# VectorE's chain waits placed ahead of the instruction that needs them, and value rows chosen in pairs of token tiles

## The chip, the cores and the metric

The kernel runs on one core of one Trainium2 chip. The metric is the device time of one execution in microseconds. TensorE, VectorE, ScalarE, GpSimd (POOL) and SyncE (SP) each run their own in-order queue of instructions, written out by hand, and meet only through semaphores.

## The reference, cut to what matters

The input x is (4, 512, 128): four batches of 512 tokens with 128 channels. Two layers run over it, each of an attention part and a feed-forward part, and each part is added to x and layer-normed:

```python
x = _layernorm(x + _L0_attn_ref(x, ...))   # softmax attention, 16 heads of 8, q and k rms-normed
x = _layernorm(x + _L0_ffn_ref(x, ...))    # 8 heads of 64, causal, with experts
x = _layernorm(x + _L1_attn_ref(x, ...))   # gated linear attention scan, gate, norm
x = _layernorm(x + _L1_ffn_ref(x, ...))    # 8 experts of 512, top 2 of 8
```

In the second part each head of each token picks one of eight value experts, and one of eight output experts:

```python
gates = sigmoid((x @ w_gate)...)                       # b h n e
gm = one_hot(argmax(gates), 8) * gates
values = einsum('bhne,ehdk,bnd->bhnk', gm, value_experts, x)
out = einsum('bhij,bhjk->bhik', softmax(causal(q k)), values)
out = einsum('bhne,ehkd,bhnk->bhnd', gm, output_experts, out).sum(heads)
```

In the fourth part every expert is computed for all tokens, and `einsum('bse,ebsd->bsd', routed, expert_out)` adds them with their weights.

## The kernel before, in words

The 512 tokens of a batch are four tiles of 128 tokens (T = 4). Each of the four parts is a stage of its own: `l0`, `ffn`, `gla`, `moe`. A stage is a generator for each engine; every `yield` ends a unit. Stages of class A (l0, gla) use the PSUM banks A0 to A2, those of class B (ffn, moe) the banks B3 to B7. `two_by_two` runs a stage of class A on one batch beside a stage of class B on another: `side_by_side` takes units from the two generators in the order of `unit_order`, which comes from the fixed table UNIT_TIMES and is the same for all engines. The order of instructions in each queue is thus fixed when the program is built. The pairs are: l0 of batch 0 alone; l0 of batch 1 beside ffn of batch 0; gla 0 beside ffn 1; gla 1 beside moe 0; l0 of batch 2 beside moe 1; the same three again for batches 2 and 3; moe of batch 3 alone.

On VectorE each stage has a chain semaphore. `link` (L1186 to L1189) lets an instruction increment it and at once queues a wait for that increment, so whatever comes next in the queue, of either stage, stands behind it. Links join the steps of the layer norm (four bn_stats at L1199, then four bn_aggr at L1202 without links), the steps of gla's rotation (L1412 to L1443), the level products of gla (L1473 to L1485) and routing.

The value selection of ffn (L1324 to L1337) has 32 units, number i for token tile t = i / 8 and expert e = i % 8. TensorE multiplies x of the tile with the expert's values into one of three banks (`ve_bank`), and does so again for unit i + 3 once the bank has been read. ScalarE copies the result of expert 0 into `vals` (L1019); the seven others are chosen by VectorE with a predicated copy (L1334), followed by a wait for its own `ve_sel`. An increment of the semaphore `passed` stands between the waits and the copy. After expert 7 GpSimd multiplies the tile by its gate (L540). The scores of ffn begin when all tiles are chosen; the first value product of attention waits for `vals_in` of all four.

In `moe`, `weigh_expert` (L1549) multiplies the output of an expert by its weights (L1553) into one of two tiles, waits for that, and adds it to the sum in tile 2 (L1556). TensorE transposes the sum after expert 7, and x + sum is normed.

## Time and profile before

| | |
|---|---|
| median of 3 runs | 1347.76 us (1346.78 to 1351.48) |
| profiled execution | 1355.14 us |
| its span, first to last instruction | 1353.4 us |
| granted TensorE clock, mean | 0.928 of full |
| TensorE busy | 1142.5 us, 84% |
| VectorE busy | 775.3 us, 57% |
| ScalarE busy | 515.6 us, 38% |
| GpSimd busy | 32.2 us, 2% |
| mean DMA rate | 29 GB/s |

The busy share is a mean over the whole span, and stages that run beside each other have different limits, so it is to be read by stretches. The record of an instruction on VectorE lasts from its start to its completion; where records of neighbours overlap, the distance of their starts is the time that the engine is held. The f32 matmuls appear as two records each. The chain of waits is the chain of work that ended last, followed back from the end.

### The profile page before, as it was taken

The numbers are of one execution on the slowest core, as the hardware profiler recorded it, in microseconds if no ns is written. First come the engines' busy times: TensorE is split into PE (matmuls) and PEld (weight loads), VectorE is DVE, ScalarE is ACT, GpSimd is POOL, SyncE is SP. The second block draws the span as 40 slices with busy tenths as digits, with TensorE's granted clock in tenths as the row PEclk, the third lists the DMA queues.
The fourth block names the chain that finished last, engine by engine and source line by source line (L and its number), as shares of the span: only waits on it lengthen the run. The fifth ranks groups of instructions, "written<-read, shape, count | busy, mean of one in ns | idle before, by whom it ended". The sixth has DMA issues, their size and how long they took to land.

```text
span 1353.4 us, 17273 instructions
## 1 busy us (share of the span) xinstructions
PE 1142.5 (84%) x4696; PEld 545.1 (40%) x4696; DVE 775.3 (57%) x1759; ACT 515.6 (38%) x1069; POOL 32.2 (2%) x31
## 2 busy tenths in 40 slices
PE   4887989997779988986888678899877799899797
PEld 1122334543336644643322233354432566446443
DVE  4753856534677656756653268564338676577422
ACT  3263146552314324234355421555340343143243
POOL 1000000000010000000000001000001000000000
PEclk8695989998999998998999979799989999899899
DMA  4522000000010001004200320000000100100000
GB/s 122 151 113 77 1 2 2 2 1 0 1 63 1 1 15 48 1 16 117 64 19 1 85 111 2 1 2 2 1 0 0 63 1 1 63 1 1 10 0 8
DMA packets 18820, 39.74 MB, mean 29 GB/s; under 512 B 3431, under 2 KB 15463, under 8 KB 17111
## 3 DMA queue, kind: packets, MB, share of 16 engines
q1 hardware_dynamic: 18716, 38.51, 9.1%
q8 instruction: 47, 0.77, 0.2%
q14 instruction: 57, 0.46, 0.1%
HBM read 30.91 MB, written 7.59 MB: 28 GB/s over the span
## 4 chain that ended last, share of the span: by engine, by line
PE 63%; DVE 20%; issue 7%; ACT 6%; DMA 2%; DVEq 1%; SPq 0%; ACTq 0%
PE bank L559 58%; DVE vals L1334 4%; DVE m_tok L1265 3%; PE bank L564 3%; PE bank L748 2%; ACT probs_a L971 2%; DVE x_tok L1209 1%; DVE ln_st_a L1199 1%; DVE tiles_b L1376 1%; DMA k_scr<-probs_a 1%; DVE ln_st_b L1199 1%; DMA region<-k_scr 1%; DVE tiles_b L1553 0%; DVE tiles_b L1310 0%; DVE region L1443 0%
## 5 line engine op out<-in xcount | busy, mean ns | idle before, releaser
L559 PE MATMUL bank<-region 128*128 128x128 f32 (+3 forms) x1120 | 269.6, 350 | 71.5 <-ACT probs_a L971 21.8
L1265 DVE TENSOR_REDUCE m_tok<-bank 128x1 f32<-128x512 f32 x256 | 169.8, 687 | 120.5 <-PE bank L559 113.0
L559 PEld LDWEIGHTS bank<-region 128*128 128x128 f32 (+2 forms) x1120 | 131.0, 156 | 254.1 <-DVE m_tok L1265 80.5
L971 ACT ACTIVATE probs_a<-bank 128x512 f32<-128x512 f32 x256 | 149.9, 596 | 200.6 <-PE bank L559 199.4
L1132 ACT ACTIVATE probs_b<-bank,b1c 128x512 f32<-128x512 f32 x128 | 87.9, 687 | 172.9 <-PE bank L559 172.9
L559 PE MATMUL bank<-experts,x_chan 128*128 128x512 f32 x256 | 132.5, 633 | 19.3 <-DVE vals L1334 18.6
L1376 DVE TENSOR_TENSOR tiles_b<-bank,tiles_b 128x512 f32<-128x512 f32 x128 | 88.1, 688 | 102.9 <-PE bank L559 99.5
L559 PE MATMUL bank<-x_chan,experts 128*128 128x512 f32 x256 | 137.4, 621 | 6.5 <-DMA region<-k_scr 6.5
L559 PE MATMUL bank<-tiles_b,experts 128*128 128x512 f32 x256 | 138.3, 622 | 0.1
L559 PE MATMUL bank<-probs_b,experts 128*128 128x512 f32 x256 | 134.8, 609 | 2.7 <-ACT tiles_b L1139 1.8
L1042 ACT ACTIVATE p_ring<-p_ring,f_negmax 128x128 f32<-128x128 f32 (+3 forms) x128 | 71.4, 558 | 88.7 <-DVE f_negmax L1353 88.2
L559 PE MATMUL bank<-f_k,f_q 128*128 128x128 f32 (+3 forms) x256 | 94.7, 453 | 11.4 <-DVE vals L1334 7.0
L1334 DVE COPY_PREDICATED vals<-oh,bank 128x512 f32<-128x512 uint32 x112 | 80.9, 722 | 29.3 <-PE bank L559 13.1
L559 PE MATMUL bank<-gmT,pick_wide 128*128 128x512 f32 x128 | 77.5, 606 | 11.8 <-DVE tiles_b L1376 9.5
L1353 DVE CUSTOM_DVE_ANT_0 p_ring<-bank,cut_row 128x128 f32<-128x128 f32 (+3 forms) x128 | 62.2, 486 | 40.0 <-PE bank L559 36.5
L559 PEld LDWEIGHTS bank<-experts,x_chan 128*128 128x128 f32 x256 | 44.4, 195 | 88.2 <-DVE vals L1334 71.1
L559 PE MATMUL bank<-probs_a,vaug 128*16 128x512 f32 x512 | 74.2, 654 | 2.1 <-ACT probs_a L971 2.1
L559 PEld LDWEIGHTS bank<-probs_b,experts 128*128 128x128 f32 x256 | 46.0, 193 | 62.8 <-issue 47.0
L1035 ACT ACTIVATE probs_b<-bank 128x128 f32<-128x128 f32 (+3 forms) x128 | 55.1, 431 | 40.9 <-PE bank L748 40.9
L1553 DVE TENSOR_TENSOR tiles_b<-bank,tiles_b 128x512 f32<-128x512 f32 x32 | 22.0, 688 | 84.7 <-PE bank L559 79.8
L559 PEld LDWEIGHTS bank<-x_chan,experts 128*128 128x128 f32 x256 | 48.9, 201 | 40.6 <-issue 36.8
L748 PE MATMUL bank<-ident,p_ring 128*128 128x128 f32 x320 | 58.0, 279 | 0.8 <-ACT probs_b L1035 0.3
(214 smaller groups left out, 1148.2 us busy)
## 6 DMA issues: line engine op xcount, KB each, us to landing
experts<-w_in SPq DMA_DIRECT2D x4, 2048.0 KB, 7.7
experts<-ve_in SPq DMA_DIRECT2D x2, 2048.0 KB, 9.4
experts<-oe_in SPq DMA_DIRECT2D x2, 2048.0 KB, 13.9
region<-q_scr SPq DMA_DIRECT2D x4, 864.0 KB
region<-k_scr SPq DMA_DIRECT2D x4, 864.0 KB
k_scr<-probs_a SPq DMA_DIRECT2D x6, 384.0 KB, 4.2
k_scr<-p_ring SPq DMA_DIRECT2D x6, 384.0 KB, 12.7
region<-q_scr SPq DMA_DIRECT2D x4, 288.0 KB
```

What stands on the lines that cost most here:

```text
L559: return pe.matmul(o, lhsT=l, rhs=r, start=start, stop=stop, skip_group_check=True)
L564: last = pe.transpose(dst[:, t * P:(t + 1) * P], src(t), w["ident"][:])
L748: last = pe.transpose(bank[B5][:, kt * P:(kt + 1) * P], p_ring[:, g % P_RING, kt * P:(kt + 1) * P], w["ident"][:])
L971: act.activation(probs_a[:, j % RING_A, :], bank[st_bank(first, j)[0]][:], ACT.Exp).then_inc(s["st_exp"], 1)
L1035: act.activation(probs_b[:, g % RING, 0:n], bank[B5][:, 0:n], ACT.Copy).then_inc(s["f_back"], 1)
L1042: act.activation(p, p, ACT.Exp, scale=-1.0, bias=f_negmax[:, t, h:h + 1], accum_out=f_den[:, t, h:h + 1]).then_inc(s["f_exp"], 1)
L1132: act.activation(probs_b[:, i % RING, :], bank[B3 + i % 2][:], ACT.Relu, bias=w["b1c"][:, i:i + 1]).then_inc(s["relu"], 1)
L1199: link(dve.bn_stats(ln["st"][:, t, :], src[:, t, :]))
L1265: dve.tensor_reduce(m_tok[:, n:n + 1], bank[s_bank(batch, first, u, n)[0]][:], AX.X, ALU.max).then_inc(s["s_max"], 1)
L1334: dve.copy_predicated(v, oh[:, heads, e].bitcast(U32).unsqueeze(2).to_broadcast([P, HF, FD]), bank[ve_bank(i)][:].rearrange("p (h k) -> p ...
L1353: dve.tensor_tensor_reduce(p_ring[:, g % P_RING, 0:n], bank[B3][:, 0:n], w["cut_row"][:, S - n:S], -1.0, 3.4e38, ALU.add, ALU.min, f_negma ...
L1376: dve.tensor_tensor(tiles_b[:, c % 2, :], bank[B4][:], tiles_b[:, 3 + duo % 2, :], ALU.mult).then_inc(s["g_in"], 1)
```

## The change

`link` no longer waits. A new function `settle` queues the wait for the last link, and is called ahead of each instruction that reads what the chain wrote, behind the waits for other engines. The four bn_stats have no wait between them, nor the two products of a level in `gla`; the update of `pre` (L1485) moves one unit later. The order of the value selection becomes (0,0) (1,0) (0,1) (1,1) ... (0,7) (1,7), then tiles 2 and 3 in the same way. A predicated copy waits for the copy two units before it (or, for expert 1, for ScalarE's copy) instead of being followed by a wait for itself. In `moe` products go to three tiles in turn, the sum is kept in tile 5, and the sum of an expert is taken after the product of the next one.

```diff
+        ve_order = [(t, e) for pair in range(0, T, 2) for e in range(EF) for t in (pair, pair + 1)]
+        firsts = list(itertools.accumulate(e == 0 for _, e in ve_order))
+        chosen = list(itertools.accumulate(e > 0 for _, e in ve_order))
...
                 for i in range(T * EF):
-                    t, e = divmod(i, EF)
+                    t, e = ve_order[i]
                     if i < 3:
                         pe.wait_ge(s["fp_sb"], at("fp_sb", TAKEN[len(PROJ) - 3 + i]))
+                    elif ve_order[i - 3][1] == 0:
+                        pe.wait_ge(s["ve_first"], at("ve_first", firsts[i - 3]))
                     else:
-                        o = i - 3
-                        if o % EF == 0:
-                            pe.wait_ge(s["ve_first"], at("ve_first", o // EF + 1))
-                        else:
-                            pe.wait_ge(s["ve_sel"], at("ve_sel", o // EF * (EF - 1) + o % EF))
+                        pe.wait_ge(s["ve_sel"], at("ve_sel", chosen[i - 3]))
...
             def chain_of(at, stage):
 
-                links = [0]
+                links, settled = [0], [0]
 
                 def link(i):
                     links[0] += 1
                     i.then_inc(s[stage + "_link"], 1)
-                    dve.wait_ge(s[stage + "_link"], at(stage + "_link", links[0]))
+
+                def settle():
+
+                    if settled[0] < links[0]:
+                        settled[0] = links[0]
+                        dve.wait_ge(s[stage + "_link"], at(stage + "_link", links[0]))
...
+            def layer_norm(at, link, settle, stage, ln, src, into, n=1, scale_row=None):
+
+                settle()
                 for t in range(T):
                     link(dve.bn_stats(ln["st"][:, t, :], src[:, t, :]))
+                settle()
                 dve.sem_inc(passed, 1)
...
                 for i in range(T * EF):
-                    t, e = divmod(i, EF)
+                    t, e = ve_order[i]
                     v = vals[:, t]
                     heads = slice(t * HF, (t + 1) * HF)
-                    if e == 0:
-                        dve.wait_ge(s["ve_first"], at("ve_first", t + 1))
-                    else:
+                    if e:
+                        if e == 1:
+                            dve.wait_ge(s["ve_first"], at("ve_first", firsts[i]))
+                        else:
+                            dve.wait_ge(s["ve_sel"], at("ve_sel", chosen[i - 2]))
                         dve.wait_ge(s["ve"], at("ve", i + 1))
                         dve.sem_inc(passed, 1)
                         dve.copy_predicated(v, oh[:, heads, e].bitcast(U32).unsqueeze(2).to_broadcast([P, HF, FD]),
                                             bank[ve_bank(i)][:].rearrange("p (h k) -> p h k", h=HF)).then_inc(s["ve_sel"], 1)
-                        dve.wait_ge(s["ve_sel"], at("ve_sel", t * (EF - 1) + e))
                     yield
...
+                    settle()
                     link(op())
                     yield
...
+                        settle()
+                        dve.wait_ge(s["lv_in"], at("lv_in", lv + 1))
                         link(dve.tensor_tensor(halves(suf)[:, :, 0], halves(suf)[:, :, 0],
                                                halves(pre)[:, :, 1, hs - 1:hs].to_broadcast([P, n, hs]), ALU.mult))
+                    yield
+                    if lv < LEVELS:
+                        settle()
                         link(dve.tensor_tensor(halves(pre)[:, :, 1], halves(pre)[:, :, 1],
                                                halves(pre)[:, :, 0, hs - 1:hs].to_broadcast([P, n, hs]), ALU.mult))
-                    yield
...
                 def weigh_expert(e):
                     dve.wait_ge(s["oe_b"], at("oe_b", e + 1))
                     dve.wait_ge(s["rb"], at("rb", e + 1))
-                    to = tiles_b[:, 2, :] if e == 0 else tiles_b[:, 3, :]
-                    dve.tensor_tensor(to, bank[B5][:], tiles_b[:, e % 2, :], ALU.mult).then_inc(s["moe_mul"], 1)
+                    settle()
+                    dve.tensor_tensor(tiles_b[:, 2 + e % 3, :], bank[B5][:], tiles_b[:, e % 2, :], ALU.mult).then_inc(s["moe_mul"], 1)
+
+                def add_expert(e):
+
                     dve.wait_ge(s["moe_mul"], at("moe_mul", e + 1))
-                    if e:
-                        total = dve.tensor_tensor(tiles_b[:, 2, :], tiles_b[:, 2, :], tiles_b[:, 3, :], ALU.add)
...
+                    settle()
+                    before = tiles_b[:, 2 + (e - 1) % 3, :] if e == 1 else tiles_b[:, 5, :]
+                    total = dve.tensor_tensor(tiles_b[:, 5, :], before, tiles_b[:, 2 + e % 3, :], ALU.add)
...
                     if c == 1 and e:
                         weigh_expert(e - 1)
+                        if e >= 3:
+                            add_expert(e - 2)
                     yield
                 yield
                 weigh_expert(EM - 1)
+                add_expert(EM - 2)
+                add_expert(EM - 1)
```

## Rows read from the trace of the kernel before

**Rows 1.** The page's chain that ended last, share of the span by line:
```profile
PE bank L559 58%; DVE vals L1334 4%; DVE m_tok L1265 3%; PE bank L564 3%; PE bank L748 2%; ACT probs_a L971 2%; DVE x_tok L1209 1%; DVE ln_st_a L1199 1%; DVE tiles_b L1376 1%; DMA k_scr<-probs_a 1%; DVE ln_st_b L1199 1%; DMA region<-k_scr 1%; DVE tiles_b L1553 0%; DVE tiles_b L1310 0%; DVE region L1443 0%
```

**Rows 2.** Windows: stretch, length, busy PE PEld DVE ACT POOL, clock, DMA, GB/s:
```profile
141.00:185.00 44.00, 38.14 (x100) 14.03 (x98) 35.03 (x54) 5.75 (x10) 4.17 (x4) 0.96 0.01 1
185.00:310.00 125.00, 117.88 (x640) 56.47 (x641) 62.97 (x163) 69.19 (x167) 0.00 (x0) 0.97 0.01 2
348.00:392.00 44.00, 31.13 (x63) 9.50 (x61) 35.65 (x47) 3.05 (x6) 5.21 (x4) 1.00 0.08 28
392.00:475.00 83.00, 78.92 (x479) 53.63 (x480) 55.79 (x156) 33.95 (x97) 1.01 (x1) 0.98 0.03 12
545.00:590.00 45.00, 45.00 (x200) 28.23 (x199) 31.16 (x66) 13.94 (x21) 0.00 (x0) 1.00 0.00 1
```

**Rows 3.** The chain of waits by line, 141 to 185 us, then 342 to 392:
```profile
by line: PE bank L559 49.3%; DVE vals L1334 24.6%; issue 11.2%; DVE m_tok L1265 10.2%; DVEq L1264 0.9%; DVEq L1336 0.7%; DVEq L1333 0.7%; DVE m_row L1270 0.7%; DVE m_rest L1271 0.7%; DVEq L1332 0.6%; DVE m_row L1272 0.5%; DVE m_row L1273 0.
by line: DVE vals L1334 36.9%; PE bank L559 17.3%; issue 12.7%; DVE region L1422 3.1%; DVE region L1443 2.5%; DVE region L1414 2.5%; DVE region L1417 2.5%; DVE region L1441 2.5%; DVEq L1332 2.1%; ACT region L1088 1.4%; DVE region L1420 1.4%
```

**Rows 4.** Timeline of VectorE beside l0: start, duration, line, op, count [idle before]:
```profile
147.00 0.72 DVE L1334 COPY_PREDICATED vals<-oh,bank 128x512 f32<-128x512 uint32 x1
147.85 0.69 DVE L1265 TENSOR_REDUCE m_tok<-bank 128x1 f32<-128x512 f32 x1
148.46 0.71 DVE L1334 COPY_PREDICATED vals<-oh,bank 128x512 f32<-128x512 uint32 x1
149.41 0.73 DVE L1334 COPY_PREDICATED vals<-oh,bank 128x512 f32<-128x512 uint32 x1 [0.24 <-DVE vals L1334]
```

**Rows 5.** Timeline of VectorE in a layer norm (one instruction: 294 and 157 ns):
```profile
506.99 1.28 DVE L1199 BATCH_NORM_STATS2 ln_st_b<-x_tok 128x6 f32<-128x128 f32 x4
508.42 0.38 DVE L1202 BATCH_NORM_AGGREGATE ln_mv_b<-ln_st_b 128x2 f32<-128x6 f32 x4
...
L1199 DVE BATCH_NORM_STATS2 ln_st_b<-x_tok 128x6 f32<-128x128 f32 x32 | 9.4, 294 | 1.1
L1202 DVE BATCH_NORM_AGGREGATE ln_mv_b<-ln_st_b 128x2 f32<-128x6 f32 x32 | 3.0, 157 | 1.2
```

**Rows 6.** Timeline of VectorE beside gla, near the end of the copies:
```profile
386.94 0.72 DVE L1334 COPY_PREDICATED vals<-oh,bank 128x512 f32<-128x512 uint32 x1 [0.69 <-PE bank L559]
387.70 1.23 DVE L1441 TENSOR_TENSOR region<-region 128x1024 f32<-128x1024 f32 x1
389.17 0.72 DVE L1334 COPY_PREDICATED vals<-oh,bank 128x512 f32<-128x512 uint32 x1 [0.24 <-DVE region L1441]
```

**Rows 7.** TensorE, value matmuls: group in 348 to 392 us, then the timeline:
```profile
L559 PE MATMUL bank<-experts,x_chan 128*128 128x512 f32 x61 | 31.2, 631 | 8.8 <-DVE vals L1334 8.7
...
344.97 8.71 PE L559 MATMUL bank<-experts,x_chan 128*128 128x512 f32 x16
...
141.21 0.38 PE L559 MATMUL bank<-region 72*128 72x512 bf16 x1
141.43 1.88 PE L559 MATMUL bank<-experts,x_chan 128*128 128x512 f32 x4
```

**Rows 8.** Timeline of VectorE beside l0, maxima with no copy between:
```profile
181.39 0.69 DVE L1265 TENSOR_REDUCE m_tok<-bank 128x1 f32<-128x512 f32 x1
182.57 0.69 DVE L1265 TENSOR_REDUCE m_tok<-bank 128x1 f32<-128x512 f32 x1 [0.48 <-PE bank L559]
```

**Rows 9.** Timeline of VectorE and TensorE at the end of the last moe:
```profile
1344.32 0.69 DVE L1553 TENSOR_TENSOR tiles_b<-bank,tiles_b 128x512 f32<-128x512 f32 x1 [3.74 <-ACT tiles_b L1139]
1345.04 0.69 DVE L1556 TENSOR_TENSOR tiles_b<-tiles_b 128x512 f32<-128x512 f32 x1
...
1345.79 0.66 PE L564 MATMUL bank<-ident,tiles_b 128*128 128x128 f32 x4 [2.06 <-DVE tiles_b L1556]
```

**Rows 10.** Timeline of GpSimd and TensorE after the copies beside gla:
```profile
390.93 2.08 POOL L540 TENSOR_TENSOR vals<-vals,gsm 128x512 f32<-128x512 f32 x1 [9.28 <-DVE vals L1334]
...
401.06 0.44 PE L559 MATMUL bank<-probs_b,vals 128*64 128x128 f32 x4
```

105 lines of the change are left out of this document (77 added, 28 removed).

## The prediction, made before the changed kernel ran

> **What bounds the kernel now.** I read the chain of waits by line first [rows 1]. TensorE's matmuls (L559) hold 58% of the span, but behind them stand VectorE lines: the predicated copies of L1334 with 4%, the row maxima of L1265 with 3%, and the bn_stats of the layer norms (L1199) with 1% in each of their two sets of tiles. Then I read busy time by stretch [rows 2], because an average hides which stretch has which limit. Three kinds are to be seen. From 185 to 310 and 392 to 475 us TensorE is busy 118 of 125 and 79 of 83 us, and from 545 to 590 us in all of it: whatever VectorE saves there is worth nearly nothing. From 348 to 392 us (value selection of batch 1 beside gla of batch 0; again from 1014) VectorE is busy 35.7 and TensorE 31.1 of 44 us, and L1334 alone holds 37% of the chain [rows 3]. From 141 to 185 us (value selection of batch 0 beside l0 of batch 1; again from 804) VectorE is busy 35.0 and TensorE 38.1 of 44 us, with 25% of the chain on L1334 and 10% on L1265. Of each copy stretch there are two, of which the rows show the first; the second is alike to 0.3 us. So the change is worth something in four copy stretches, in the layer norms, and at the ends of moe.
>
> **What a chain wait costs.** VectorE's records overlap when nothing stands between them. A maximum (0.69) starts at 147.85 and the copy behind it at 148.46: 0.61 apart, 0.08 less than it lasts [rows 4]. Behind a copy stands its own wait: the maximum starts 0.85 later (147.00 to 147.85) though the copy lasts 0.72, and a second copy 0.95 later (148.46 to 149.41). The layer norm has both forms side by side [rows 5]: four bn_stats with a wait behind each take 1.28, so (1.28 - 0.294) / 3 = 0.33 apart; four bn_aggr without take 0.38, so (0.38 - 0.157) / 3 = 0.075 apart, again 0.08 less than one lasts. An op without a wait behind it thus holds VectorE for its duration less 0.08: 0.64 for a copy, 0.21 for a bn_stats.
>
> A rule of the Trainium skill speaks against this: VectorE: DVE Perf Modes, section The DRAIN you can't avoid, says that the next op starts only when the pipe is empty, that eight copies take 13.88 us with a semaphore after each or only after the last, and so that one should minimize ops and not semaphores. By that rule the saving would be nil. The rows above disagree with it; it stays as rival 2.
>
> **Copies beside gla (two stretches).** In these 44 us stand 28 copies and some 19 gla ops, with hardly a gap that is not a wait of VectorE on itself [rows 6]. By neighbours: copy to copy 10 times at 0.96; gla op to copy 17 times, duration plus 0.24 (L1441 at 387.70 lasts 1.23, copy at 389.17), since the gla op's wait, the wait for TensorE and the `passed` increment then run one after the other; copy to gla op 18 times at 0.76 (386.94 to 387.70). After the change a copy waits for the copy two before it, the last one into its own token tile, and a gla op for the gla op in front of the copy; both are done by then. So 10 x (0.96 - 0.64) = 3.2, 17 x (0.24 + 0.08) = 5.4 and 18 x (0.76 - 0.64) = 2.2: 10.8 us. The pair order takes something back: the first copy is of the third matmul, not the second, 1.1 us later (8 of them take 8.71 [rows 7]), and at the second pair two units run without a copy, of which I put 0.3 in the open as gla ops fill most. 10.8 - 1.4 = 9.4. Does TensorE allow it? It idles 8.8 us in front of the value matmuls of this stretch, nearly all on L1334; 32 of them at 0.94 (the two of four records at 141.43 take 1.88) are 30 us [rows 7], against some 34 left for VectorE. It does. Twice: **18.8**, bounds 6 (a wait for TensorE at each third copy) and 10.8 in each stretch.
>
> **Copies beside l0 (two stretches).** Copy to maximum 17 times at 0.85, to be 0.64: 3.6; copy to copy 10 times at 0.95 to 0.97: 3.2; one more into L1270: 0.2. Sum 7.0. The late first copy costs 0.4 here, as maxima fill the time. TensorE needs 32 x 0.94 and 30 scores of 0.22 (141.21 to 141.43 [rows 7]): 36.7 of 44 us, near enough to count. But a maximum also waits for its score, and that score for the maximum before it: maxima with no copy between are 1.18 apart (181.39 to 182.57), VectorE idle 0.48 of it [rows 8]. So I take 5.5 of the 6.6, bounds 2.5 and 7. Twice: **11.0**.
>
> **Layer norms.** Three waits less in each: 3 x (0.33 - 0.21) = 0.35. Each of the four batches has five norms (l0, ffn, gla twice, moe), 20 in all: 12 of set a, 15.4 us at 1.28, and 8 of set b, 10.2 us. The chain holds 1% (13.5 us) of each set, rounded [rows 1], so nearly all are on it. 18 x 0.35 = **6.2**; bounds 3 and 7.
>
> **Moe.** Within an expert product and sum were 0.72 apart [rows 9] and are now independent; beside l0 that is on the path only in part: **1.0** from 7 experts x 0.22, bounds 0 and 3. At its end the order turns against the change. Before: product 7, sum, transposes (1344.32, 1345.04, 1345.79). Now: product 7, sum 6, sum 7, since sum 6 stands behind product 7 in VectorE's queue though it could have run before. That is one op without a wait more, 0.69 - 0.08 = 0.61, on the path where TensorE waits for L1556, 2.06 us here [rows 9]; I count all four batches: **-2.4**, bounds -2.4 and 0.
>
> **Edits at nothing.** In the gla levels the sixteen-odd waits between level products move too, and the update of `pre` goes one unit later, in front of the take of a level. TensorE covers this from 392 to 475 and from 545 to 590 us [rows 2]; without this cover 9 levels x 4 waits x 0.12 = 4 us per batch would be to gain, so bounds 0 and 4 in all. Chains in which each op needs the last (route, first_max, the splits of q and k) keep their spacing. The multiply on GpSimd now comes for two tiles at once at the end of the copies. It takes up to 2.08 there and the first value matmul comes at 401.06, 10 us after it starts [rows 10]; two in a row need 4.2, so 6 us of cover remain. If that cover were gone, 2.1 us per ffn. SP's and POOL's queues keep their order; the load of w1 waits for the last value matmul and only comes earlier. The new waits stand in front of ops whose giver ended one op before; where gla ops are adjacent nothing changes.
>
> **Sum.** 18.8 + 11.0 + 6.2 + 1.0 - 2.4 = 34.6 us. The profiled execution took 1355.1 (span 1353.4), so 1320.5 against it; it lies 7.4 above the median of the three runs, 1347.8, and against that 34.6 less is 1313. I say 1314. Adding the lower bounds (two stretches of 6, two of 2.5, 3, 0, -2.4) gives 17.6 or 1330, the upper ones (21.6, 14, 7, 3, 4, -2.4) 47 or 1301.
>
> **Rivals.** (1) Half of it: another wait steps in. For it: maxima 1.18 apart where no copy stands between [rows 8], and a pair's first copy that waits for a matmul which waits for the last copy of the pair before. Against it: three banks, and TensorE idle 8.8 us in a gla stretch. Time: the lower bounds above, 1330. (2) The chain waits cost nothing by themselves, and ops stay as far apart as now. For it: each 0.85 or 0.96 could be the sequencer's own work on a copy. Against it: a maximum to a copy, with the same wait and increment between, takes 0.61. Then only the losses remain: 4 x 0.72 at moe's ends and 2 x (1.4 + 0.4) at the starts, 6.5 us, 1354: within 0.5%, which is about what a measurement of this kernel can tell from no change. (This is what the rule of the Trainium skill, VectorE: DVE Perf Modes, section The DRAIN you can't avoid, would make of it.) (3) Slower: TensorE's clock. The granted clock is 0.97 and 0.98 of the upper level, 2.4 GHz, in the long busy stretches [rows 2]; if fuller copy stretches ahead of them lower it, the 506 us of 185 to 310, 392 to 475, 545 to 590 and their repeats grow. At 0.91 that is 506 x (0.97 / 0.91 - 1) = 33 us, the whole gain: from there on down it decides; at 0.89 the time is 1347.8 - 34.6 + 45.5 = 1359. Against it: 1.00 was granted in 45 us without any idle.
>
> **Chances.** Forecast 0.68, its own range 1303 to 1323; rival 1 0.20; rival 2 0.07; rival 3 0.03; 0.02 for more than 45 us. Faster by over 0.5% is the first two and the last, 0.90; within 0.5% 0.07; slower 0.03. The range for 8 in 10 takes the forecast and most of rival 1: 1302 to 1334.
>
> **What would show it.** Right: copy to maximum and copy to copy 0.64 apart; a gla op followed by a copy at its duration less 0.08; the gla copy stretch near 34 us instead of 44 and the l0 one near 38; four bn_stats in 0.93; at moe's end two sums between the last product and the transposes, which start 2.1 us after the product instead of 1.47; TensorE's busy time and the clock as before. Wrong: copies still 0.85 or 0.96 apart (rival 2); 0.64 apart but with new gaps that TensorE's banks end (rival 1); a clock under 0.92 in the long stretches (rival 3).

## The result

The changed kernel takes 1287.9 us, median of 4 runs (1286.7 to 1288.8). The kernel before, run beside it, takes 1347.3 (4 runs, 1340.0 to 1351.5): a ratio of 0.956, with a 95% interval of 0.952 to 0.961. The prediction was 1314, with 1302 as its lower end. It had the sign and the place right and the size wrong: 59.5 us went where 34.6 were counted.

Part of that lies in the base. The kernel before was run again beside each of the four sets of experiments, with medians of 1339.8 (19 runs, 1334.6 to 1355.2), 1341.2, 1341.7 and 1340.6, and its repeated profile has a span of 1333.8 us where the first has 1353.4. Against 1340 the change is worth 52 us; the section "Why the prediction was off" takes this apart.

The page of the changed kernel's profile (span 1285.0 us), first the busy time by engine, then the chain that ended last, by line. It answers [rows 1]:

```profile
PE 1109.4 (86%) x4696; PEld 536.2 (42%) x4696; DVE 740.8 (58%) x1759; ACT 515.7 (40%) x1069; POOL 31.7 (2%) x31
...
PE bank L564 62%; DVE m_tok L1286 3%; PE bank L569 3%; PE bank L751 2%; ACT probs_a L974 2%; DVE vals L1366 1%; DMA experts<-w_in 1%; DVE x_tok L1219 1%; DMA k_scr<-probs_a 1%; DVE tiles_b L1412 1%; DMA region<-k_scr 1%; DVE ln_st_a L1208 1%; DVE region L1485 0%; DVE tiles_b L1624 0%; DVE tiles_b L1338 0%
```

L1366 is the predicated copy, L1334 before: from 4% of the chain to 1%. L1208 is bn_stats, 1% in each of two sets before, now 1% in one. TensorE's share (L564, L559 before) rises from 58 to 62%.

The stretches that answer [rows 2], in the same order (stretch, length, busy PE, PEld, DVE, ACT, POOL, granted clock, DMA share, GB/s):

```profile
132.00:168.00 36.00, 33.81 (x98) 13.72 (x97) 31.74 (x55) 5.37 (x9) 4.17 (x4) 1.00 0.01 2
168.00:291.00 123.00, 116.39 (x620) 54.44 (x620) 60.10 (x154) 68.38 (x165) 0.00 (x0) 0.94 0.01 2
330.00:363.00 33.00, 29.40 (x64) 10.73 (x63) 30.92 (x48) 4.10 (x7) 4.96 (x4) 1.00 0.06 16
363.00:446.00 83.00, 79.96 (x498) 54.45 (x499) 54.11 (x157) 34.40 (x98) 0.91 (x1) 1.00 0.05 21
508.00:553.00 45.00, 44.62 (x208) 28.71 (x209) 30.35 (x71) 13.75 (x20) 0.00 (x0) 1.00 0.00 1
```

With nearly the same instructions, the copy stretch beside l0 takes 36 us where it took 44, and the one beside gla 33 where it took 44. In the second, TensorE now idles 3.6 us instead of 12.9: both engines are nearly full, and neither has much left to give there. The stretches that TensorE fills are as long as before, within 2 us. The chain of waits by line says the same, 132 to 168 us, then 326 to 363 (it answers [rows 3]):

```profile
by line: PE bank L564 66.5%; issue 13.5%; DVE m_tok L1286 12.0%; DVE vals L1366 6.7%; DVEq L1364 0.9%; DVEq L1363 0.8%; DVEq L1285 0.4%; PE bank L631 0.3%; DVEq L1365 0.2%; DVEq L1361 0.1%
by line: PE bank L564 68.4%; DVE vals L1366 11.7%; issue 6.1%; DVE region L1485 4.3%; DVE region L1455 3.3%; DVE region L1458 1.8%; DVE region L1459 1.8%; ACT region L1093 1.6%; DVEq L1197 0.6%; DVEq L1365 0.4%; DVEq L1364 0.1%; DVEq L1477 
```

Beside gla the copies held 37% and TensorE 17% of the chain; now it is 12% and 68%. The bound has changed hands.

Next, VectorE's timeline, which answers [rows 4], [rows 6], [rows 5] and [rows 9] in this order (start, duration, line, operation, count, idle before):

```profile
133.78 0.68 DVE L1286 TENSOR_REDUCE m_tok<-bank 128x1 f32<-128x512 f32 x1
134.37 0.72 DVE L1366 COPY_PREDICATED vals<-oh,bank 128x512 f32<-128x512 uint32 x1
134.99 0.67 DVE L1286 TENSOR_REDUCE m_tok<-bank 128x1 f32<-128x512 f32 x1
...
136.79 1.32 DVE L1366 COPY_PREDICATED vals<-oh,bank 128x512 f32<-128x512 uint32 x2
...
357.15 1.92 DVE L1366 COPY_PREDICATED vals<-oh,bank 128x512 f32<-128x512 uint32 x3
358.98 1.20 DVE L1482 TENSOR_TENSOR region<-region 128x1024 f32<-128x1024 f32 x1
360.11 1.31 DVE L1366 COPY_PREDICATED vals<-oh,bank 128x512 f32<-128x512 uint32 x2
...
744.99 0.87 DVE L1208 BATCH_NORM_STATS2 ln_st_b<-x_tok 128x6 f32<-128x128 f32 x4
746.00 0.38 DVE L1212 BATCH_NORM_AGGREGATE ln_mv_b<-ln_st_b 128x2 f32<-128x6 f32 x4
...
1275.64 0.69 DVE L1617 TENSOR_TENSOR tiles_b<-bank,tiles_b 128x512 f32<-128x512 f32 x1 [3.85 <-ACT tiles_b L1142]
1276.25 1.48 DVE L1624 TENSOR_TENSOR tiles_b<-tiles_b 128x512 f32<-128x512 f32 x2
```

A maximum follows a copy after 0.62 us instead of 0.85, three copies in a row take 1.92, so 0.60 apart instead of 0.96, a copy follows the gla operation of 1.20 after 1.13 instead of 1.47. Four bn_stats take 0.87 instead of 1.28; the bn_aggr, which had no waits between them, still 0.38. The last row is the loss: two sums stand between the last product and the transposes, which start 2.14 us behind the product instead of 1.47.

Of TensorE the trace shows the value matmuls of 330 to 363 us as a group, the transposes at the end of the last moe, and the first value matmul of the attention; of GpSimd the two multiplies together ([rows 7, 9, 10] before):

```profile
L564 PE MATMUL bank<-experts,x_chan 128*128 128x512 f32 x62 | 29.2, 615 | 1.0 <-DVE vals L1366 0.8
...
360.89 3.02 POOL L545 TENSOR_TENSOR vals<-vals,gsm 128x512 f32<-128x512 f32 x2 [12.74 <-DVE vals L1366]
370.54 0.44 PE L564 MATMUL bank<-probs_b,vals 128*64 128x128 f32 x4
...
1277.78 0.66 PE L569 MATMUL bank<-ident,tiles_b 128*128 128x128 f32 x4 [2.66 <-DVE tiles_b L1624]
```

TensorE waited 8.8 us ahead of value matmuls in that stretch and now waits 1.0. The multiplies end at 363.91, 6.6 us ahead of their reader: that cover held.

### The profile page after: what moved, and what is told of

It is laid out like the page before. It is cut to its first block, busy times and chain, and to the rows that moved or that the text cites. A ratio compares the mean times of both kernels' runs of the same rounds, so it can differ in the third digit from the quotient of the medians.

```text
span 1285.0 us, 17158 instructions
## 1 busy us (share of the span) xinstructions
PE 1109.4 (86%) x4696; PEld 536.2 (42%) x4696; DVE 740.8 (58%) x1759; ACT 515.7 (40%) x1069; POOL 31.7 (2%) x31
## 4 chain that ended last, share of the span: by engine, by line
PE 68%; DVE 15%; issue 7%; ACT 6%; DMA 3%; DVEq 1%; SPq 0%; ACTq 0%
PE bank L564 62%; DVE m_tok L1286 3%; PE bank L569 3%; PE bank L751 2%; ACT probs_a L974 2%; DVE vals L1366 1%; DMA experts<-w_in 1%; DVE x_tok L1219 1%; DMA k_scr<-probs_a 1%; DVE tiles_b L1412 1%; DMA region<-k_scr 1%; DVE ln_st_a L1208 1%; DVE region L1485 0%; DVE tiles_b L1624 0%; DVE tiles_b L1338 0%
## 5 line engine op out<-in xcount | busy, mean ns | idle before, releaser
L564 PE MATMUL bank<-region 128*128 128x128 f32 (+3 forms) x1120 | 259.3, 338 | 61.0 <-ACT probs_a L974 22.4
L564 PEld LDWEIGHTS bank<-region 128*128 128x128 f32 (+2 forms) x1120 | 125.6, 149 | 231.8 <-ACT probs_a L974 76.2
L564 PE MATMUL bank<-x_chan,experts 128*128 128x512 f32 x256 | 137.0, 619 | 6.6 <-DMA region<-k_scr 6.6
L564 PE MATMUL bank<-probs_b,experts 128*128 128x512 f32 x256 | 136.6, 616 | 2.7 <-ACT tiles_b L1142 1.8
L564 PE MATMUL bank<-tiles_b,experts 128*128 128x512 f32 x256 | 135.8, 612 | 0.1
L564 PE MATMUL bank<-experts,x_chan 128*128 128x512 f32 x256 | 124.7, 614 | 2.2 <-DVE vals L1366 1.5
L564 PE MATMUL bank<-f_k,f_q 128*128 128x128 f32 (+3 forms) x256 | 93.7, 448 | 7.2 <-DVE f_negmax L1385 4.0
L1385 DVE CUSTOM_DVE_ANT_0 p_ring<-bank,cut_row 128x128 f32<-128x128 f32 (+3 forms) x128 | 62.4, 487 | 39.5 <-PE bank L564 38.5
L1366 DVE COPY_PREDICATED vals<-oh,bank 128x512 f32<-128x512 uint32 x112 | 77.0, 714 | 13.6 <-PE bank L564 12.2
L564 PE MATMUL bank<-gmT,pick_wide 128*128 128x512 f32 x128 | 76.6, 599 | 9.0 <-DVE tiles_b L1412 6.6
L564 PEld LDWEIGHTS bank<-experts,x_chan 128*128 128x128 f32 x256 | 47.0, 194 | 62.9 <-DVE vals L1366 33.3
L564 PEld LDWEIGHTS bank<-probs_b,experts 128*128 128x128 f32 x256 | 46.6, 195 | 63.6 <-issue 47.9
L564 PE MATMUL bank<-probs_a,vaug 128*16 128x512 f32 x512 | 70.7, 625 | 2.4 <-ACT probs_a L974 2.4
L1038 ACT ACTIVATE probs_b<-bank 128x128 f32<-128x128 f32 (+3 forms) x128 | 55.2, 431 | 42.7 <-PE bank L751 42.6
L564 PEld LDWEIGHTS bank<-x_chan,experts 128*128 128x128 f32 x256 | 48.4, 199 | 40.8 <-issue 37.0
```

The source lines that it names most:

```text
L564: return pe.matmul(o, lhsT=l, rhs=r, start=start, stop=stop, skip_group_check=True)
L1038: act.activation(probs_b[:, g % RING, 0:n], bank[B5][:, 0:n], ACT.Copy).then_inc(s["f_back"], 1)
L1366: dve.copy_predicated(v, oh[:, heads, e].bitcast(U32).unsqueeze(2).to_broadcast([P, HF, FD]), bank[ve_bank(i)][:].rearrange("p (h k) -> p ...
L1385: dve.tensor_tensor_reduce(p_ring[:, g % P_RING, 0:n], bank[B3][:, 0:n], w["cut_row"][:, S - n:S], -1.0, 3.4e38, ALU.add, ALU.min, f_negma ...
```

## The experiments

Time by landmarks makes the runs comparable. One is the span from the reciprocal of ffn's gate to the first masked score of the attention behind it: it holds one copy stretch and what follows it. The four of them, in order (beside l0, gla, l0, gla), with two more spans, in the profiled execution of each kernel. The profiled execution of copies_only took 1330.4 us where its median is 1315.1; like the first profile of before it has a stretch of 34 us at the lower clock from 98 us on, ahead of all these spans.

```
kernel             reciprocal to first score   first score to      gla beside
                   l0    gla   l0    gla       ffn's x add (gla)   moe
before             55.5  65.0  57.3  65.1      99.0  99.0          96.3  96.3
before, repeated   54.0  63.4  56.9  64.7      99.6  99.2          96.6  96.6
copies_only        48.4  60.4  51.1  60.1      99.6  100.4         96.5  96.7
chains_only        55.7  61.8  54.3  61.7      98.1  98.8          94.0  93.8
order_kept         49.6  54.6  49.2  54.9      98.2  99.2          94.1  93.6
changed            48.1  52.3  47.8  52.4      96.9  96.8          93.9  94.2
changed, repeated  48.0  52.3  47.9  51.9      98.1  99.3          93.7  93.9
```

The theory at the start: the waits behind copies and bn_stats were on the path, and without them each operation holds VectorE for less than it lasts. Its rival: the time comes from somewhere else, the order in pairs or TensorE's clock.

**The copies alone: copies_only.** The kernel before, with the order in pairs and the copy's wait two back. All other chains keep their waits.

```diff
-                    t, e = divmod(i, EF)
+                    t, e = ve_order[i]
...
-                        dve.wait_ge(s["ve_first"], at("ve_first", t + 1))
+                        if e == 1:
+                            dve.wait_ge(s["ve_first"], at("ve_first", firsts[i]))
+                        else:
+                            dve.wait_ge(s["ve_sel"], at("ve_sel", chosen[i - 2]))
...
-                        dve.wait_ge(s["ve_sel"], at("ve_sel", t * (EF - 1) + e))
```

> The kernel before with only the pair order of the value selection and its waits two copies back; all other chain waits stay behind their giver. Own savings: 7.4 us in each copy stretch beside l0, and beside gla 10 x 0.36 + 18 x 0.12 - 0.9 = 4.9, so 24.6 us, ratio 0.982. Clock: in addition the lower clock goes behind these stretches, 6 to 12 us more, ratio 0.973 to 0.978.

Measured: 1315.1 us, ratio 0.978 (0.972 to 0.984), 25 us off. The interval holds both figures of the expectation.

**The chains alone: chains_only.** The changed kernel with the order of before and the copy's own wait behind it again.

```diff
-        ve_order = [(t, e) for pair in range(0, T, 2) for e in range(EF) for t in (pair, pair + 1)]
+        ve_order = [(t, e) for t in range(T) for e in range(EF)]
...
+                        dve.wait_ge(s["ve_sel"], at("ve_sel", t * (EF - 1) + e))
```

> The changed kernel with the value selection as it was (tile after tile, each copy followed by its own wait). Own savings: gla op to copy 17 x 0.34 = 5.8 twice, layer norms 20 x 0.40 = 8.0, moe ends 4 x -0.9: 16 us, ratio 0.988. Clock: hardly more, as TensorE's gap before the first score stays: 0.985 to 0.988.

Measured: 1327.6, ratio 0.989 (0.985 to 0.994), 12 us off. The two halves make 37 us, the whole 52. Half of the missing 15 are in the copies beside gla: from first to last copy these take 42.7 us before, 36.9 with the copies alone, 39.1 with the chains alone, so 5.8 and 3.6 off, but 29.4 with both, 13.3 off. That is 3.9 more than the sum, in each of two stretches. Most of the rest is in the time from first score to x add beside gla, where the table has 98 to 100 with either half and 96.9 with both; the paragraph on the clock below shows that this part comes in some executions and not in others. VectorE's timelines show why, first copies_only:

```profile
354.95 0.41 DVE L1423 TENSOR_SCALAR region<-region 128x512 f32<-128x512 f32 x1
355.70 1.33 DVE L1339 COPY_PREDICATED vals<-oh,bank 128x512 f32<-128x512 uint32 x2 [0.34 <-DVE region L1423]
```

and chains_only:

```profile
356.36 0.73 DVE L1364 COPY_PREDICATED vals<-oh,bank 128x512 f32<-128x512 uint32 x1 [0.24 <-DVE vals L1364]
357.21 0.69 DVE L1457 SCALAR_TENSOR_TENSOR region<-region 128x512 f32<-128x512 f32 x1
357.82 0.72 DVE L1364 COPY_PREDICATED vals<-oh,bank 128x512 f32<-128x512 uint32 x1
358.67 0.69 DVE L1458 SCALAR_TENSOR_TENSOR region<-region 128x512 f32<-128x512 f32 x1
```

Gla operation and copy alternate. With the copies freed, the gla operation's own wait still blocks, and behind it stand the copy's waits (two back, and TensorE's) and an increment: the gap is 0.34 us, wider than the 0.24 of before [rows 6]. With the chains freed, gla operation to copy is 0.61, but the copy's own wait blocks, now with the gla operation's wait behind it: copy to gla operation 0.85 instead of 0.76. So each half gives part of its gain to the other's wait; only where neither blocks does the pair run at 0.6 a piece. VectorE's gap behind a blocking wait thus grows with the entries that stand behind it in the queue: 0.04 to 0.05 with none (gap between the records of bn_stats: 0.33 less 0.29), 0.13 with one (from a copy to a maximum, which waits for its score [rows 4]), 0.24 with two, 0.34 with three.

**The order of before, wait one back: order_kept.** All of the change, but tile by tile: a copy waits in front of itself for the copy just before it.

```diff
-        ve_order = [(t, e) for pair in range(0, T, 2) for e in range(EF) for t in (pair, pair + 1)]
+        ve_order = [(t, e) for t in range(T) for e in range(EF)]
...
-                            dve.wait_ge(s["ve_sel"], at("ve_sel", chosen[i - 2]))
+                            dve.wait_ge(s["ve_sel"], at("ve_sel", chosen[i - 1]))
```

> The changed kernel with token tiles chosen one after the other: a copy waits in front of itself for the copy right before it. It tells what the waits give and what the pairs give. Own savings: copy to copy stays at 0.96, copy to maximum falls to 0.61 (17 x 0.24 = 4.1 beside l0), beside gla 17 x 0.34 + 18 x 0.15 = 8.5, so 2 x 12.6 + 8.0 - 3.6 = 29.6 us, ratio 0.978. If the pairs gave nothing it would be 0.956 as the changed kernel.

Measured: 1294.5, ratio 0.966 (0.959 to 0.972), 16 us faster than expected: the sum behind the expectation left out the same things as the forecast did (see the next section). Against the changed kernel the medians differ by 6.6 us, with intervals that overlap; the table's four copy spans make 208.3 us here and 200.6 in the changed kernel, 7.7 less. So the order in pairs is worth about 7 us of the 52, and the rest comes with the waits' place. Its timeline beside l0:

```profile
136.99 0.67 DVE L1286 TENSOR_REDUCE m_tok<-bank 128x1 f32<-128x512 f32 x1
137.59 0.71 DVE L1366 COPY_PREDICATED vals<-oh,bank 128x512 f32<-128x512 uint32 x1
138.54 0.73 DVE L1366 COPY_PREDICATED vals<-oh,bank 128x512 f32<-128x512 uint32 x1 [0.24 <-DVE vals L1366]
```

Where another operation stands between two copies, its wait is met and costs nothing (0.60 from maximum to copy); where two copies adjoin, the old 0.24 is there. Pairs remove exactly that.

**The norms' waits: norm_waits_back.** The changed kernel with a wait behind each bn_stats.

```diff
                     link(dve.bn_stats(ln["st"][:, t, :], src[:, t, :]))
+                    settle()
```

> The changed kernel with a wait behind each bn_stats, as before. Own savings on the path: 20 norms x 0.40 = 8.0 us: 1296, ratio 0.967. Forecast was 6.2: 1294. Rival: other work runs beside most norms, which gives back half: 1291 to 1292. If longer gaps of TensorE at the norms bring longer stretches at the lower clock behind them, more than 1297.

Measured: 1300.8 (1295.6 to 1310.7), ratio 0.972 (0.963 to 0.981), 11 to 13 us above the changed kernel, 8.8 in span (1293.8). Its bn_stats are back at the old length:

```profile
748.02 1.28 DVE L1208 BATCH_NORM_STATS2 ln_st_b<-x_tok 128x6 f32<-128x128 f32 x4
```

0.40 us in each of 20 norms is 8.0, so most of them are on the path. Whether all are is not shown: the four runs lie 15 us apart, and against the second profile of the changed kernel (span 1289.1) the difference in span is 4.7.

**The moe: moe_back and sum_first.** First product, wait and sum again right behind each other, in the tiles of before; then the changed order with the last product behind the sum of the expert before.

```diff
+                    dve.wait_ge(s["moe_mul"], at("moe_mul", e + 1))
+                    if e:
+                        total = dve.tensor_tensor(tiles_b[:, 5, :], tiles_b[:, 5, :], tiles_b[:, 3, :], ALU.add)
...
-                add_expert(EM - 2)
-                add_expert(EM - 1)
```

> The changed kernel with moe's product and sum as before: the sum right behind its product, with the wait between. If moving the sums was worth something within moe (forecast 1.0 us) and cost at its ends (forecast 2.4 us), this kernel is 1.4 us faster than the changed one: 1286.5, ratio 0.960. If the ends cost 0.97 each, as the profile after shows at one of them, 1285. If the sums' shift to a later unit frees more than thought, it is slower: over 1290.

```diff
-                weigh_expert(EM - 1)
                 add_expert(EM - 2)
+                weigh_expert(EM - 1)
```

> The changed kernel with the sum of expert 6 put ahead of the product of expert 7 in VectorE's queue, where it can run while that product waits for its weights. The changed kernel stands at 1287.85 us, 0.961 of the 1339.8 us that 19 runs of before gave. If the third op at the end of moe is on the path, 0.6 to 1.0 us goes at each of four ends: 1284 to 1285.5, ratio 0.958 to 0.960, and from product 7 to the last layer norm's first add 2.2 us instead of 3.2 in the profile. Rival: another wait is as late (the bias of expert 7 on ScalarE, the other stage's work), and only the last moe, which runs alone, gains 0.7 to 1.

Measured: 1288.2 (ratio 0.960, 0.952 to 0.967) and 1287.0 (0.961, 0.953 to 0.970): neither can be told from the changed kernel. In the trace both halves of the edit are there. From the last x add of moe's batch to the other batch's, which holds the end of moe, moe_back takes 7.1 us and the changed kernel 7.9; gla beside moe takes 94.7 and 94.4 in moe_back and 93.9 and 94.2 in the changed kernel. About 0.8 is lost at an end, some 0.5 won in front of it. In sum_first the first of these spans is 7.3, twice, so the sum put ahead wins 0.6 there, which the whole time doesn't resolve.

**Gla's level waits: levels_back.** The waits again behind each level product, the update of `pre` again in its own unit.

```diff
                         link(dve.tensor_tensor(halves(q_lv[lv % 2][:, c])[:, :, 1], halves(qc[:, c])[:, :, 1],
                                                halves(pre)[:, :, 1], ALU.mult))
+                        settle()
```

> The changed kernel with the gla level products' waits behind their giver again and the update of pre back in its old unit. The forecast put these edits at nothing, since TensorE is busy 95 to 100% there: then the time is that of the changed kernel, ratio 0.961. Against the second profile of before, the four level stretches (first score or first take to the product with the gate) are 1.5 to 2.7 us shorter each after the change: if the moved waits did that, this kernel is 6 to 8 us slower, 1294 to 1296, ratio 0.966 to 0.967.

Measured: 1290.8 (ratio 0.963, 0.958 to 0.967) in a span of 1285.3, beside 1289.4 for the changed kernel run with it (span 1289.1, ratio 0.960, 0.955 to 0.965; its expectation follows). In the whole time no difference can be told. The trace has one: from first score to x add beside gla levels_back takes 98.0 and 97.9 us, and the changed kernel 96.8 both times, all four at a granted clock of 1.00; the other kernels with 1.00 there (moe_back, sum_first, norm_waits_back, more_waits, gaps_filled) take 96.6 to 97.1. So these edits are worth some 1.2 us at each of two places, and nothing beside moe.

The 2.5 us that gla beside moe gained (96.6 to 94.0) are in this kernel too. They are at one place, TensorE's wait for the last operation of gla's rotation, here in the repeated profile of before and then in the changed kernel, with the granted clock behind it:

```profile
528.43 3.00 PE L559 MATMUL bank<-region 128*128 128x128 f32 x16 [2.25 <-DVE region L1443]
528.40:533.00 4.60, 4.57 (x19) 3.63 (x20) 4.06 (x9) 0.00 (x0) 0.00 (x0) 0.63 0.00 0
...
508.38 2.05 PE L564 MATMUL bank<-region 128*128 128x128 f32 x16 [1.34 <-DVE region L1485]
508.30:513.00 4.70, 4.62 (x23) 3.19 (x24) 4.63 (x13) 0.69 (x1) 0.00 (x0) 1.00 0.00 0
```

The gap falls from 2.25 to 1.34 us, and the 3.4 us at the lower level behind it are gone. That holds at both such places of every kernel: a gap of 2.23 to 2.25 and the lower level behind it in the two profiles of before, in copies_only and before_filled (8 of 8), a gap of 1.33 to 1.56 and the upper level in the ten kernels' profiles with the moved chains (20 of 20). Half of 3.4 us, 1.7, is the estimate of what the clock gave; the gap gave 0.9. Since the copies', norms', moe's and levels' waits are each put back in one of these ten without losing it, the waits of the rotation itself are what is left; they were not put back by themselves.

> The changed kernel once more, for a second profile of it and a ratio from the same chip as the two beside it: 0.957 to 0.964. If the stretch of 13.7 us at 1.2 GHz behind the first copies beside l0 (169.9 us in the profile after) belongs to the program, it is there again; if it is chance, the stretch from the first score to the first o_norm is some 3 us shorter.

**Is it the number of waits, or whether one blocks? more_waits.** The changed kernel, with two more increments and one more wait, met long before, in front of nearly every copy.

```diff
                         else:
                             dve.wait_ge(s["ve_sel"], at("ve_sel", chosen[i - 2]))
+                            dve.sem_inc(passed, 1)
+                            dve.wait_ge(s["ve_first"], at("ve_first", firsts[i]))
+                            dve.sem_inc(passed, 1)
```

> The changed kernel with three more queue entries ahead of each of 96 copies (a wait that is met long before, and two increments of a semaphore that nobody waits for). It tells what a wait costs that does not block. Theory: nothing, since the queue runs ahead while the copy before is in work; copies stay 0.60 apart and the time is the changed kernel's, ratio 0.961. Rival: each entry costs its own 0.05 us, as the gaps of 0.04, 0.13, 0.24 and 0.34 us behind one to four entries in the kernels before suggest: copies 0.75 apart, 96 x 0.15 = 14 us on VectorE, of which the copy stretches take 8 to 14: 1296 to 1302, ratio 0.967 to 0.972.

Measured: 1289.7, ratio 0.963 (0.956 to 0.970), span 1285.1. The timeline beside l0:

```profile
134.22 0.68 DVE L1286 TENSOR_REDUCE m_tok<-bank 128x1 f32<-128x512 f32 x1
134.81 0.72 DVE L1369 COPY_PREDICATED vals<-oh,bank 128x512 f32<-128x512 uint32 x1
135.42 0.68 DVE L1286 TENSOR_REDUCE m_tok<-bank 128x1 f32<-128x512 f32 x1
```

Still 0.59 and 0.61 apart, and from first to last of 28 copies it takes 32.2 and 29.6 us instead of 31.9 and 29.4. Three more entries in the queue cost next to nothing as long as none blocks, as if the queue were read while the operation before still runs; it takes a blocking wait to lay them open.

**The base: before_again.** The kernel before, unchanged.

> The kernel before once more, for a second profile. Theory 'own savings': the 59 us come from VectorE's shorter spacing alone, and the stretches at the lower clock (195.6 us of the profile of before, 130.7 of the one after) fall by chance; this profile then shows them at other places, and TensorE's busy sum anywhere between 1105 and 1145 us. Theory 'clock': they stand behind gaps of TensorE that the program fixes, so this profile shows some 180 to 200 us of them, among them short ones right behind the last value matmul beside gla (near 391 and 1057 us), and a TensorE busy sum near 1140 us. Ratio 1.00 either way.

Measured: 1340.3, ratio 1.000 (0.996 to 1.004), profiled span 1333.8. Busy time of the page, and TensorE beside l0 of the first batch:

```profile
PE 1122.3 (84%) x4696; PEld 539.1 (40%) x4696; DVE 774.8 (58%) x1759; ACT 515.2 (39%) x1069; POOL 32.5 (2%) x31
...
100.00:110.00 10.00, 6.73 (x40) 1.84 (x40) 0.55 (x2) 5.44 (x11) 0.00 (x0) 1.00 0.39 127
...
376.00:383.00 7.00, 5.15 (x21) 4.53 (x21) 3.50 (x10) 0.49 (x2) 2.08 (x1) 0.53 0.59 250
```

The first profile of the same kernel has in these places:

```profile
PE 1142.5 (84%) x4696; PEld 545.1 (40%) x4696; DVE 775.3 (57%) x1759; ACT 515.6 (38%) x1069; POOL 32.2 (2%) x31
...
100.00:110.00 10.00, 9.47 (x32) 0.98 (x24) 0.00 (x0) 4.89 (x9) 0.00 (x0) 0.50 0.29 125
...
391.00:396.00 5.00, 4.20 (x21) 3.77 (x21) 2.34 (x5) 0.49 (x2) 2.01 (x1) 0.66 0.63 269
```

The same 4696 matmuls took 20 us less. One execution was granted 0.50 from 100 to 110 us, the lower level of 1.2 GHz, the other 1.00 there, the upper of 2.4; in the first it takes, from the third normed group of attention heads to the fourth (o_norm in the kernel), 18.9 us, in the other 13.6. What TensorE did before was alike (7.0 us busy of 90 to 100 in both), so that does not say why. The profile on which the prediction was built was one with this long stretch. Of the two theories of the expectation each had a part: the short stretches at the lower clock behind the last value matmul beside gla are there again (376 and 1038 us), so they belong to the program, while the sum of all stretches at that level is 140.9 us instead of 195.6, so the long one near 98 us does not.

**The clock: before_filled and gaps_filled.** The last row of both fences is the moment behind the first score beside gla: TensorE had idled 3.5 us, and 0.66 and 0.53 were granted. In the changed kernel it idles 1.6 us there, and 363 to 446 has 1.00. Is the gain then the clock's? The first kernel is the kernel before with matmuls that compute nothing, put into TensorE's waits in the stretch beside gla; the second is sum_first with such matmuls in the norms' gaps ahead of ffn, moe and the first l0.

```diff
+            def fill(n, to):
+                for _ in range(n):
+                    mm(bank[to][:], w["ident"][:], w["fwq"][:])
...
+                    if batch[1] == 1 and i >= 12 and i % 4 == 0:
+                        fill(1, B6)
                     mm(bank[ve_bank(i)][:], xT[:, t * P:(t + 1) * P], w["ve"][:, e, :]).then_inc(s["ve"], 1)
...
+                        if batch[1] == 1:
+                            fill(3, B6)
```

> The kernel before with eight idle matmuls (identity by a weight tile, into a bank that nobody reads, 0.86 us each at full clock) in TensorE's gaps of the copy stretch beside gla of batches 1 and 3: five between value matmuls, three ahead of the first score; VectorE's work and all results unchanged. Theory 'clock': TensorE's idle time of 3.5 us there goes, and with it the stretch at 1.2 GHz right behind it (391.7 to 395.2 us in the profile of before), worth 1.7 us at each of the two places: ratio 0.997, and no lower clock between 376 and 400 us. Theory 'own savings': the lower clock is there nevertheless, and the time is the same or up to 3 us longer, ratio 1.000 to 1.002.

```diff
+                if batch[1] == 1:
+                    fill(2, B6)
                 class_b_free(pe, "ffn", batch)
...
+                if batch[1] == 0:
+                    fill(2, B6)
                 class_b_free(pe, "moe", batch)
...
+                if first:
+                    fill(3, A2)
                 pe.wait_ge(s["l0_out"], at("l0_out", 1))
```

> The changed kernel with the sum of expert 6 ahead of product 7, and with idle matmuls (0.86 us each at full clock, into a bank that nobody reads) in TensorE's gaps at layer norms: two in each of the four gaps of 2.3 us ahead of the next ffn or moe, three in the 3.9 us gap at the end of the first l0. Results unchanged. If the lower clock follows such gaps because TensorE is idle in them, the stretches behind them (3.4 to 6.8 us in the profile after, four times, and 6.8 to 10 us behind the first l0) go, and half of each is won: 1274 to 1280 us, ratio 0.951 to 0.955. If it follows for another reason, they stay and the time is that of sum_first, 1287, ratio 0.960, or up to 3 us more where a filler delays the next matmul.

Measured: 1338.8, ratio 1.000 (0.996 to 1.004), and 1287.5, ratio 0.959 (0.955 to 0.963). Before_filled, TensorE ahead of the first scores and the stretch behind them:

```profile
378.13 2.74 PE L559 MATMUL bank<-fwq,ident 128*128 128x512 f32 x6
381.77 0.49 PE L559 MATMUL bank<-f_k,f_q 128*128 128x128 f32 x2 [0.91 <-DVE vals L1343]
...
381.70:390.00 8.30, 6.66 (x45) 5.56 (x46) 5.78 (x17) 2.55 (x11) 2.08 (x1) 1.00 0.41 174
```

The gap is 0.91 instead of 3.47 and the clock stays at 1.00; from first score to x add it takes 97.6 us, twice, instead of 99.0 to 99.6. All profiles together, two such places in each:

```
gap of TensorE ahead of first score beside gla       lower level in or right behind it
3.5         before, before repeated                  4 of 4
2.1 to 2.9  copies_only, order_kept, chains_only     6 of 6
1.6         the changed kernel twice, moe_back,      2 of 16 (both in the changed
            sum_first, norm_waits_back, levels_back,   kernel, repeated)
            more_waits, gaps_filled
0.9         before_filled                            0 of 2
```

So the shorter gap mostly keeps the upper level, worth 1.4 to 2 us at each of two places, but not in every execution: the repeated profile of the changed kernel has 98.1 and 99.3 us there, hardly less than before. The copies beside l0 have a part by the clock too. With waits behind them they take 38.1 us where the clock is 1.00 throughout, 39.5 to 39.6 with 3.4 us at the lower level among them and 40.9 with 6.8, which came in 5 of 8 stretches; with the waits moved none of 20 stretches had any.

The clock did not give the main part. The stretches at the lower level sum to 140.9 us in the repeated profile of before, and to 130.7 and 145.5 in the two of the changed kernel, whose spans are 48.8 and 44.7 us shorter: half of 10 us at most, an estimate, goes to the clock. Nor is before_filled faster as a whole; its interval of 0.4% to either side would hide the expected 0.3%, but its time from the reciprocal to the first score is 65.1 and 65.0, as before. Gaps_filled, TensorE ahead of ffn's gate:

```profile
308.13 1.88 PE L564 MATMUL bank<-fwq,ident 128*128 128x512 f32 x4
310.62 1.10 PE L564 MATMUL bank<-fgate,x_chan 128*128 128x64 f32 x8 [0.61 <-DVE ln_mv_b L1223]
```

The gap of 2.33 us is down to 0.61, and the time stays at 1287.5, not the 1274 to 1280 of the first theory. Where gla runs beside moe, the stretch at the lower level behind the filled gap shrinks from 6.8 to 3.4 us, and yet this span takes 94.1 and 93.9 us as without fillers: no gain is seen. The changed kernel or sum_first remains the fastest version.

## Why the prediction was off

By its own terms, against the repeated profile of before (span 1333.8) and that of the changed kernel (1285.0), which differ by 48.8 us:

```
term                        forecast  measured
copies beside gla, two      18.8      11.1 + 12.3 = 23.4
copies beside l0, two       11.0      5.9 + 9.1 = 15.0
layer norms                  6.2      8.0 (0.40 x 20); 8.8 by norm_waits_back
moe, within and ends        -1.4      about 0 by moe_back (not resolved)
"edits at nothing"           0        gla beside moe 2.7 + 2.4;
                                      behind the first score beside gla 2.7 + 2.4,
                                      beside l0 -3.9 + 1.3
sum                         34.6      54 (some norms lie within the other spans)
```

**Right.** The mechanism: a wait behind its giver was on VectorE's path, and moved in front of the one that needs it, it goes. The places: the four copy stretches, the norms, and a loss at moe's ends (0.7 to 0.8 each). The rule of the Trainium skill, under VectorE: DVE Perf Modes, section The DRAIN you can't avoid, that a semaphore after each copy costs nothing extra, would have made it 1354 as the prediction read it. This case's runs disagree with that reading: the same copies stand 0.60 us apart without a blocking wait and 0.76 to 0.96 with one, and rival 2 is out by 66 us. The prediction left out that the same section says that a next op that is not held starts earlier, and with this the 0.60 agree. It is the wait that costs and not the semaphore, since each copy of the changed kernel still increments its own. The cover for GpSimd's multiplies held (6.6 us), and the idle 8.8 us of TensorE did leave the room that rival 1 denied.

**The step that failed first: the size of an operation without a wait.** The prediction took 0.64 for a copy (duration less 0.08) from rows of a maximum in front of a copy and of bn_aggr. The runs show 0.60 to 0.61, less 0.12; other operations stay at 0.07 to 0.10 less. Recounted with that, and with the widths by neighbour, 10 x 0.36 + 17 x 0.34 + 18 x 0.15 = 12.1 us in a stretch beside gla instead of 10.8. From first to last copy 13.3 are measured; where the other 1.2 come from is not isolated. The late first copy is there, 0.9 us later behind the first value matmul (3.33 instead of 2.39 beside l0), but lies outside that measure, so 12.4 are left against a forecast of 9.4. By the table's spans it is 11.1 and 12.3, which is 4.6 us more in two stretches.

Beside l0 it was 4.0 more, and this is mostly the clock of the two executions that are compared. The second stretch of before repeated has 6.8 us at the lower level among its copies and takes 40.9 us instead of 38.1. Without these 2.8 the two make 12.2 against 11.0. (That the two stretches were alike to 0.3 us, as the prediction has it, doesn't hold for the copies of its own profile either: 39.6 and 38.1.)

A bn_stats holds VectorE 0.19 instead of 0.21. With all 20 norms on the path instead of 18 that is 1.8 more, 2.6 by norm_waits_back's first span.

**The second: an upper bound without room.** The upper end of a gla stretch, 10.8, was the forecast's own sum without the late copy, so an error in the 0.64 could only fall outside it. That the two halves together gave 15 us more than apart is no error of the forecast, which moved both.

**The third: what was held at nothing, and the clock taken as it was.** The forecast put the chains beside gla and moe at nothing, since TensorE is busy there. They gave 5.1 us: TensorE did wait 2.25 us for the rotation, now 1.34, and the lower level behind that gap went. The levels' edits gave some 1.2 twice. Rival 3 had the wrong sign: fuller copy stretches didn't lower TensorE's clock, the shorter gaps mostly kept it up. From first score to x add beside gla it was 96.9 instead of 99 in one profile of the changed kernel and 98.1 and 99.3 in the other. Beside l0 it went both ways: 168 to 291 has 0.94 (0.97 before), and in the first pair of batches first score to x add takes 127.0 us in both profiles of the changed kernel, 121.7 in order_kept and more_waits, 123.1 in levels_back. Against the repeated profile of before that is a loss of 3.9 us. The first profile of before has the same 127.0 in its second pair of batches, so it isn't the change's alone, and the runs don't say what sets it off.

**The fourth: the base.** A median of three runs lay 8 us above that of 19, and the profiled execution 20 us in span above its own repeat. That is 8 of the 26 us by which 1314 missed; the steps above are the other 18 or so (4.6 + 4.0 + 1.8 + 1.4, and 5.1 + 5.1 - 2.6 for what was held at nothing, 19.4, with some norms counted twice).

**Open.** Why the clock falls near 100 us in some executions of a kernel and not in others; and where the late low stretch behind the first score of batch 0 comes from.

## What to carry to other kernels

Put a wait in front of the operation that needs it, and put something independent between it and its giver: a wait that is met costs next to nothing, as three more queue entries per copy showed; one that blocks lays open every queue entry behind it. Where two streams share an engine, move the waits of both: one alone gave 25 and 12 us here, both together 52. And before a forecast is made against three runs and one profile, look at how far runs of the same kernel lie apart, and at the granted clock of its slices: here that was 8 us in the median and 20 in the span. A shorter gap of TensorE can be worth more than its own length, because the lower clock behind it may go with it.

## What the runs showed of the hardware

- VectorE starts an operation that no wait blocks 0.07 to 0.12 us before the record of the one before ends (copies of 0.72, 0.60 apart), and behind a blocking wait 0.04 to 0.34 after it, by how many queue entries stand behind the wait.
- Three queue entries more ahead of each copy, all met, cost 0.2 to 0.3 us in a stretch of 28 copies (more_waits: 29.6 and 32.2 us against 29.4 and 31.9).
- TensorE's granted clock fell to the lower level at gaps of 2.1 to 3.5 us ahead of the first score beside gla in 10 of 10 places, at 1.6 us in 2 of 16, at 0.9 in none of 2; ahead of gla's first level matmul at 2.2 us in 8 of 8 and at 1.3 to 1.6 in none of 20. The two kinds of place have different work around them and are not to be pooled.
- Two executions of the same kernel differ by 20 us in TensorE's busy time with the same 4696 matmuls (1142.5 and 1122.3).
